# A graph network on one core: one table of block numbers, its own semaphores for one store of the first pass, and buffers doubled by turn in two stages

## The chip, the cores and the metric

The kernel runs on one core of one Trainium2 chip. The metric is the device time of one launch in microseconds, median of several runs. The core's engines are TensorE (PE in the rows, its weight loads PEld), VectorE (DVE), ScalarE (ACT), GpSimd (POOL) and SyncE (SP), which only issues DMAs; a q behind a name is the engine's instruction queue. The engines run side by side and meet at semaphores.

## What is computed

A graph of 3125 nodes (16 features) with 103125 directed edges, sorted by `dst`, runs through four parts, each added to x and followed by a layer norm (the norms and the small node matrices are left out here):

```python
# 1, first part: rows of x gathered by dst and summed by src
out = segment_sum(x[dst][dst], src)
# 2, sheaf: a two-layer map of (x[src], x[dst]) and of (x[dst], x[src]) gives a reflector for either end
F_s, F_d = householder(reflection(xs, xd)), householder(reflection(xd, xs))
L_sd = -einsum('eki,ekj->eij', F_s, F_d)
out = relu(x - add_at(src, coef * L_sd @ xd) - add_at(dst, coef * L_sd.T @ xs))
# 3, two graph convolutions: out[d] += (x @ W)[s] * dinv[s] * dinv[d]
# 4, egnn, 4 layers of width 128
ef = silu(silu(concat(h[row], h[col], edge_attr) @ w1 + b1) @ w2 + b2) * edge_mask
agg = segment_sum(ef, row)
h = (h + silu(concat(h, agg) @ n1) @ n2) * node_mask
```

## The kernel before

Nodes are cut into 25 blocks of 125 (`BLOCKS`, `BN`). A first stage, `sort_edges`, gives every edge a slot, so that the slots of a tile of 256 belong to few blocks. A turn is 4 tiles (`GROUP`), 8 columns of 128 slots (`NS`), and there are 107 turns (`TURNS`). Of a turn's four tiles two are "pure" in their groups of 64 slots (`CPT` = 4 chunks each) and two are mixed. TensorE must know to which block each tile and each chunk belongs: `sort_edges` writes the numbers into two tables in SBUF, `tile_block` (4 a turn) and `dst_block` (8 a turn), and every stage loads them into TensorE's registers (TENSOR_LOAD in the rows) and uses them as offsets of its matmul operands.

All edge stages are loops over the 107 turns, two turns to a loop body, so that buffers may alternate (`b` is 0 or 1). Order between engines is only by semaphores; within an engine it is the order of the code. The stages run one after another:

- `first_pass`. VectorE (L754 to L783) builds a turn's one-hot matrices `hots[b]`, SyncE stores them (L707, 625 KB). TensorE (L823 to L839) transposes them and the edge attributes into four PSUM banks, ScalarE (L901) copies these to `ohT_sb`, `odT_sb`, `atT_sb` and `pairs`, SyncE stores the first three (L710). TensorE also sums rows of y (L815) and degrees (L845, L848); GpSimd (L725, L731) gathers the rows for the mixed tiles, four gathers a turn. All four stores of a buffer count on the semaphore `stored[b]`, and both VectorE and ScalarE wait for all four of two turns ago before they overwrite. TensorE loads block numbers (L808, L809) in the middle of a turn.
- `sheaf_edges`. For each tile TensorE (`hidden`, L1153 to L1161) multiplies the stored one-hots with the node rows and adds the rows that GpSimd gathered (`gather_half`, L113 to L126: a copy of 4 indices, then 4 gathers, twice a turn). `idx` and `rows` have one buffer each, by half turn; GpSimd may refill a half when TensorE (`z_done`) and ScalarE (`x_in`) have read it, in the previous turn. ScalarE, TensorE and VectorE compute reflectors and messages, TensorE sums them two turns later (`sums`).
- `conv_edges`, called twice. SyncE loads the one-hots `ohT` in two halves (L1494), each into the place of the previous turn's half, and `one_hots_dst` (L1498). TensorE fetches rows (`fetch`, L1533), ScalarE and VectorE spread them (L1583, L1609, L1613), TensorE sums (`sums`, L1543, L1549). A turn on TensorE is fetch(i,0), sums(i-1,1), fetch(i,1), sums(i,0); the block numbers are loaded inside sums(i,0) and after sums(i-1,1).
- `egnn`, 4 layers, each with the same loop. A half turn on TensorE begins with L1876; matmuls of three steps are interleaved by `one_step` over eight s. It loads the tile numbers (L1854) in the first half at s = 3 and the chunk numbers (L1857) in the second half at s = 3.

## Time and profile before

| | us |
|---|---|
| runs before | 8620.22, 8630.42, 8634.17 |
| median | 8630.42 |
| profiled execution, its time | 8641.27 |
| profiled execution, its span | 8639.5 |
| TensorE busy | 6870.9 (80%) |
| VectorE busy | 4568.7 (53%) |
| ScalarE busy | 2919.2 (34%) |
| GpSimd busy | 4065.5 (47%) |

The span runs from the first to the last instruction of the profiled execution; its time has 1.8 us more around it. Busy times are sums over all stages. The mean granted clock of TensorE is 0.941 of full speed. A stretch or a group of instructions is read by its own rows; these follow after the change.

### The profile page before, as it was taken

The page shows a single profiled execution, that of the slowest core. Times are in us where ns is not written, and L with a number is a line of the kernel's source. Part 1 is how long each engine was busy: PE and PEld are TensorE (multiplying, and loading weights), DVE is VectorE, ACT ScalarE, POOL GpSimd, SP SyncE. Part 2 cuts the span into 40 slices and gives each one's busy share as a digit, 9 for nine tenths or more (in the row PEclk, how much of TensorE's full clock was granted, in tenths as well). Part 3 has the DMA queues.
Part 4 walks back from the last instruction along what each step waited for, and adds up shares of the span by engine and source line. Part 5 has one row for each costly group of instructions (what it writes and reads, how often), then busy time and mean ns, then how long its engine had stood idle before and what let it go on. Part 6 is the DMA issues. An engine that isn't in the chain of part 4 may idle for free. (4 is left out here: it accounts for less than half of the span.)

```text
span 8639.5 us, 220986 instructions
## 1 busy us (share of the span) xinstructions
PE 6870.9 (80%) x59081; PEld 5438.1 (63%) x59082; DVE 4568.7 (53%) x13691; ACT 2919.2 (34%) x6193; POOL 4065.5 (47%) x4594
## 2 busy tenths in 40 slices
PE   1666555666668888887887869998999899989998
PEld 1444444666646666664444448886888788878887
DVE  6555554444456666665555554445444544554454
ACT  3111112444422222222222224444444444444443
POOL 1777774444447677660000005553555355535553
PEclk9999999999977778788999989999999999999999
DMA  1000003443434333343434433333333333333333
GB/s 36 4 4 4 4 4 107 117 116 115 115 83 114 110 110 112 110 113 95 126 114 119 126 97 98 97 97 73 97 97 97 72 99 96 97 72 99 97 97 66
DMA packets 607354, 757.12 MB, mean 88 GB/s; under 512 B 127745, under 2 KB 492028, under 8 KB 606916
## 3 DMA queue, kind: packets, MB, share of 16 engines
q1 hardware_dynamic: 484836, 570.59, 21.8%
q0 software_dynamic: 122464, 185.93, 10.6%
q8 instruction: 19, 0.31, 0.0%
q14 instruction: 35, 0.29, 0.0%
HBM read 621.42 MB, written 134.70 MB: 88 GB/s over the span
## 5 line engine op out<-in xcount | busy, mean ns | idle before, releaser
L1815 POOL DMA_INDIRECT egnn_rows_gathered<-egnn_table_of_dst,egnn_index_buf x1712 | 1650.3, 964 | 754.2 <-issue 418.1
L1900 PE MATMUL egnn_feature_psum<-egnn_edge_w,egnn_hidden 128*128 128x128 f32 x6848 | 1339.8, 277 | 0.3
L1904 PE MATMUL egnn_sum_psum<-egnn_one_hot_weighted,egnn_edge_features 128*128 128x125 f32 x6848 | 1311.2, 274 | 1.5 <-DVEq L2110 1.5
L1861 PE MATMUL egnn_hidden_psum<-egnn_one_hot_chunk,egnn_rows_of_src_parts 125*128 125x256 bf16 x5136 | 1247.8, 277 | 0.0
L1996 ACT ACTIVATE egnn_hidden<-egnn_hidden_psum,egnn_biases 128x512 f32<-128x512 f32 x856 | 588.8, 688 | 1651.3 <-PE egnn_feature_psum L1900 1632.9
L2091 DVE TENSOR_TENSOR egnn_sums<-egnn_sums,egnn_sum_psum 128x125 f32 x1712 | 488.1, 285 | 1203.4 <-PE egnn_sum_psum L1904 1058.5
L1809 POOL COPY egnn_index_buf<-kept_slot_records 128x4 int32 (+1 forms) x428 | 80.1, 187 | 2176.9 <-DMA egnn_table_of_dst<-egnn_rows_of_dst 1497.1
L126 POOL DMA_INDIRECT heaf_edges_rows_gathered<-sheaf_table_of_dst,sheaf_edges_index_buf x856 | 904.4, 1057 | 377.3 <-issue 183.1
L1900 PEld LDWEIGHTS egnn_feature_psum<-egnn_edge_w,egnn_hidden 128*128 128x128 f32 x6848 | 1041.3, 192 | 38.7 <-issue 1.5
L2081 DVE TENSOR_SCALAR egnn_one_hot_weighted<-kept_iota,egnn_turn_records 128x125 f32<-128x125 f32 x3424 | 979.1, 367 | 141.1 <-DVE egnn_sums L2091 87.7
L1904 PEld LDWEIGHTS egnn_sum_psum<-egnn_one_hot_weighted,egnn_edge_features 128*128 128x128 f32 x6848 | 1035.4, 192 | 2.2 <-ACT egnn_feature_psum L2001 2.2
L354 POOL DMA_INDIRECT slot_table<-sort_edges_record_buf,sort_edges_row_buf x806 | 850.1, 1055 | 390.4 <-issue 236.5
L1543 PE MATMUL _edges_sum_of_pairs_psum<-conv_edges_rows_by_block,nv_edges_one_hot_dst_low 128*125 128x400 f32 x1712 | 771.1, 552 | 143.0 <-DVE conv_edges_rows_by_block L1613 108.4
L1866 PE MATMUL egnn_hidden_psum<-egnn_one_hot_dst_chunk,egnn_rows_of_dst_parts 125*128 125x64 bf16 x10272 | 883.7, 193 | 0.0
L1866 PEld LDWEIGHTS egnn_hidden_psum<-egnn_one_hot_dst_chunk,egnn_rows_of_dst_parts 125*128 x10272 | 811.7, 99 | 36.1
L1861 PEld LDWEIGHTS egnn_hidden_psum<-egnn_one_hot_chunk,egnn_rows_of_src_parts 125*128 x5136 | 469.8, 102 | 208.6 <-issue 196.7
L1182 PE MATMUL eaf_edges_block_sum_psum<-_edges_messages_by_block,af_edges_one_hot_dst_low 128*125 128x400 f32 x856 | 527.3, 706 | 3.5 <-DVE heaf_edges_message_parts L1358 3.5
L2001 ACT COPY egnn_feature_psum<-egnn_b_everywhere 128x512 f32<-128x512 f32 x856 | 504.9, 590 | 27.2
L1999 ACT ACTIVATE egnn_edge_features<-egnn_feature_psum 128x512 f32<-128x512 f32 x856 | 504.5, 589 | 3.4 <-PE egnn_feature_psum L1900 3.4
L731 POOL DMA_INDIRECT first_pass_y_gathered<-y_table,first_pass_index_buf x428 | 416.7, 974 | 188.0 <-issue 103.3
L1871 PE MATMUL egnn_hidden_psum<-kept_ident,egnn_rows_gathered 128*128 128x128 f32 x1712 | 500.1, 292 | 1.6 <-DMA egnn_rows_gathered<-egnn_table_of_dst,egnn_index_buf 1.6
L1613 DVE TENSOR_TENSOR conv_edges_rows_by_block<-conv_edges_rows,v_edges_one_hot_dst_high 128x400 f32<-128x400 f32 x856 | 454.1, 572 | 33.2
(385 smaller groups left out, 11997.3 us busy)
## 6 DMA issues: line engine op xcount, KB each, us to landing
egnn_one_hot_chunk<-one_hot_src_T SPq DMA_DIRECT2D x856, 125.0 KB
conv_edges_one_hots_dst<-one_hots SPq DMA_DIRECT2D x214, 375.0 KB, 3.2
one_hots<-first_pass_one_hots SPq DMA_DIRECT2D x107, 625.0 KB
sheaf_edges_one_hots<-one_hots SPq DMA_DIRECT2D x107, 625.0 KB, 4.1
conv_edges_one_hot_chunk<-one_hot_src_T SPq DMA_DIRECT2D x428, 125.0 KB
egnn_one_hot_dst_chunk<-one_hot_dst_T SPq DMA_DIRECT2D x856, 62.5 KB
egnn_attr_chunk<-attr_parts_T SPq DMA_DIRECT2D x856, 36.0 KB
egnn_rows_gathered<-egnn_table_of_dst,egnn_index_buf POOLq DMA_INDIRECT x1712
```

The costliest lines, as they stand in the source:

```text
L126: gp.indirect_dma_start(rows[:, s, :], None, table, bass.IndirectOffsetOnAxis(ap=idx[:, s:s + 1], axis=0)).then_inc(gathered[u], 16)
L354: gp.indirect_dma_start(m.slots, bass.IndirectOffsetOnAxis(ap=row_buf[:, h, j:j + 1], axis=0), rec_buf[:, h, j, :], None).then_inc(scatter ...
L1182: nc.tensor.matmul(psP[0:BN, MIXED], dlo[b][:, u, s, :], wide[b][:, u, s, :, :].rearrange("p b f -> p (b f)"), start=False, stop=False, sk ...
L1543: nc.tensor.matmul(psP[0:BN, MIXED], dlo[:, u, s, :], wide[:, u, s, :, :].rearrange("p b f -> p (b f)"), start=False, stop=False, skip_gro ...
L1815: gp.indirect_dma_start(q_got[b][:, u, s, :], None, m.tab3, bass.IndirectOffsetOnAxis(ap=idx[b][:, u, s:s + 1], axis=0))\
L1861: return nc.tensor.matmul(psZ[u][:, v * TILE:(v + 1) * TILE], flat(rows[:, bass.ds(blk[t], 1), k, :]), ohT[b][:, t * TILE:(t + 1) * TILE], ...
L1866: nc.tensor.matmul(psZ[u][:, c * GSZ:(c + 1) * GSZ], flat(rows_d[:, bass.ds(dblk[u * CPT + c], 1), k, :]), odT[b][:, u * TILE + c * GSZ:u ...
L1900: return nc.tensor.matmul(psY[u][:, s * HID:(s + 1) * HID], hid[:, u, s * P:(s + 1) * P], w_2[:, :], start=False, stop=(s == SUBW - 1), sk ...
L1904: return nc.tensor.matmul(psS[u][:, s // SUBS * BN:(s // SUBS + 1) * BN], ef[:, 2 * b + u, s, :], oh[:, 2 * b + u, s, :], start=(s % SUBS ...
L1996: return nc.scalar.activation(hid[:, u, :], psZ[u][:, 0:WIDE], ACT.Silu, bias=biases[:, 0:1])
L2001: return nc.scalar.copy(psY[u][:, 0:WIDE], b2_all[:, :])
L2081: last = nc.vector.tensor_scalar(oh[:, 2 * b + u, s, :], m.iota[:, 1:BN + 1], r[:, W_REL:W_REL + 1], r[:, W_EW:W_EW + 1], ALU.is_equal, AL ...
```

## The change

1. `first_pass`. The hots store counts on new semaphores `hots_out[b]`; SyncE issues it for turn i + 1 before it waits for ScalarE's copies of turn i. VectorE waits for `hots_out[b]` alone, ScalarE for the other three stores. TensorE loads a turn's block numbers at the head of that turn.
2. The two tables become one, `blocks`, with 12 numbers a turn (`TURN_BLOCKS`), and TensorE loads all 12 with one instruction, except in the sheaf stage, where the source side still loads the first 4 by themselves and the sums load 12. VectorE's load in the egnn stays at 4. The end of `sort_edges` writes the numbers in the new layout.
3. `sheaf_edges`. `idx` and `rows` are doubled by turn; GpSimd copies 8 indices and gathers 8 times, and waits for the readers of two turns ago.
4. `conv_edges`. `ohT` is doubled by turn and loaded whole (250 KB) once `fetched` of two turns ago is there. The load of 12 stands inside sums(i,0).
5. `egnn`. The load of 12 stands in the first half at s = 3; there is none in the second half.

```diff
+def load_blocks(eng, m, i, regs):
+
+    eng.load(regs, m.blocks[0:1, bass.ds(i * TURN_BLOCKS, len(regs))])
...
+def block_registers(eng, name, n=TURN_BLOCKS):
+
+    return [[eng.alloc_register(f"{name}_block{b}{k}") for k in range(n)] for b in range(2)]
...
+            link(V.memset(m.blocks[:, TURNS * TURN_BLOCKS:], 0))
+            of_turn = m.blocks[:, 0:TURNS * TURN_BLOCKS].rearrange("o (t w) -> o t w", w=TURN_BLOCKS)
+            of_tile = of_turn[:, :, 0:GROUP].rearrange("o t (u v) -> o t u v", v=2)
...
+            def keep_hots(i, b):
+                sp.wait_ge(hot_ready, i + 1)
+                sp.dma_start(of_turn(m.hots, i), hots[b][:, :, :].rearrange("p q f -> p (q f)")).then_inc(hots_out[b], 16)
+
             def turn(i, b, n):
-                sp.wait_ge(hot_ready, i + 1)
-                sp.dma_start(of_turn(m.hots, i), hots[b][:, :, :].rearrange("p q f -> p (q f)")).then_inc(stored[b], 16)
+                if not isinstance(i, int) or i < TURNS - 1:
+                    keep_hots(i + 1, 1 - b)
                 sp.wait_ge(copied, i * 8 + 12)
                 for table, own in ((m.ohT, ohT_sb), (m.odT, odT_sb), (m.atT, atT_sb)):
                     sp.dma_start(of_turn(table, i), own[b][:, :]).then_inc(stored[b], 16)
 
-            in_turns(sp, turn)
-            sp.wait_ge(stored0, 64 * ((TURNS + 1) // 2))
-            sp.wait_ge(stored1, 64 * (TURNS // 2))
+            keep_hots(0, 0)
+            turn(0, 0, 0)
+            turn(1, 1, 0)
+            with sp.Fori(0, (TURNS - 3) // 2) as k:
+                turn(k * 2 + 2, 0, None)
+                turn(k * 2 + 3, 1, None)
+            turn(TURNS - 1, 0, None)
+            for b, uses in ((0, (TURNS + 1) // 2), (1, TURNS // 2)):
+                sp.wait_ge(stored[b], 48 * uses)
+                sp.wait_ge(hots_out[b], 16 * uses)
...
-                    dve.wait_ge(stored[b], n * 64)
+                    dve.wait_ge(hots_out[b], n * 16)
...
             def turn(i, b, n):
+                load_blocks(pe, m, i, regs[b])
                 pe.wait_ge(hot_ready, i + 1)
                 for u in range(2):
                     turn_over(i, u, b)
@@ -871,13 +874,9 @@
                         pair_sums(i, 0, b)
                     elif not isinstance(i, int) or i >= 1:
                         pair_sums(i - 1, 1, 1 - b)
-                        load_blocks(i + 1, 1 - b)
-                    else:
-                        load_blocks(1, 1)
                     degrees(u, b)
                     mixed_sums(u, b, n).then_inc(summed, 1)
 
-            load_blocks(0, 0)
             in_turns(pe, turn)
...
-                    act.wait_ge(stored[b], n * 64)
+                    act.wait_ge(stored[b], n * 48)
...
-        idx = sb(nc, ctx, "index_buf", [P, NS], I32)
-        rows = sb(nc, ctx, "rows_gathered", [P, NS, T1W])
+        idx = [sb(nc, ctx, f"index_buf{b}", [P, NS], I32) for b in range(2)]
+        rows = [sb(nc, ctx, f"rows_gathered{b}", [P, NS, T1W]) for b in range(2)]
...
-            with gp.Fori(0, TURNS) as i:
-                for h in range(2):
-                    gather_half(nc, gp, m, i, h, idx, rows, m.tab1, gathered, (z_done, x_in), idx_ready)
+
+            def turn(i, b):
+                if not isinstance(i, int):
+                    gp.wait_ge(z_done, (i - 2) * GROUP + (GROUP + GROUP))
+                    gp.wait_ge(x_in, (i - 2) * GROUP + (GROUP + GROUP))
+                    gp.sem_inc(m.pool_steps, 1)
+                nc.gpsimd.tensor_copy(idx[b][:, :], (m.meta[:, i * NS:(i + 1) * NS, W_DST] if isinstance(i, int) else
+                                                     m.meta[:, bass.ds(i * NS, NS), W_DST]).bitcast(I32)).then_inc(idx_ready, 1)
+                gp.wait_ge(idx_ready, i + 1)
+                gp.sem_inc(m.pool_steps, 1)
+                for s in range(NS):
+                    gp.indirect_dma_start(rows[b][:, s, :], None, m.tab1,
+                                          bass.IndirectOffsetOnAxis(ap=idx[b][:, s:s + 1], axis=0)).then_inc(gathered[b][s // SUBS], 16)
+
+            turn(0, 0)
+            turn(1, 1)
+            with gp.Fori(0, (TURNS - 3) // 2) as k:
+                turn(k * 2 + 2, 0)
+                turn(k * 2 + 3, 1)
+            gp.wait_ge(z_done, (TURNS - 3) * GROUP + (GROUP + GROUP))
+            gp.wait_ge(x_in, (TURNS - 3) * GROUP + (GROUP + GROUP))
+            turn(TURNS - 1, 0)
...
-                pe.wait_ge(gathered[u], i * 32 + 32)
+                pe.wait_ge(gathered[b][u], n * 32 + 32)
...
-                hidden(i, 2, blk[2])
-                load_src(i + 1, 1 - b)
+                    sums(1, 0, sb_, sum_blk)
+                hidden(i, 2, blk[2], b, n)
+                load_blocks(pe, m, i + 1, regs[1 - b])
                 reflectors(i, 1)
-                hidden(i, 3, blk[3])
+                hidden(i, 3, blk[3], b, n)
                 if summing or (isinstance(i, int) and i == 2):
-                    load_sums(j + 1 if summing else 0, 1 - sb_ if summing else 0)
+                    load_blocks(pe, m, j + 1 if summing else 0, sum_regs[1 - sb_ if summing else 0])
                 reflectors(i, 2)
...
-        ohT = sb(nc, ctx, "one_hot_chunk", [BN, GROUP * TILE], BF16)
+        ohT = [sb(nc, ctx, f"one_hot_chunk{b}", [BN, GROUP * TILE], BF16) for b in range(2)]
...
-                for u in range(2):
-                    sp.wait_ge(fetched, i * 2 + (u + 1))
-                    cols = slice(u * 2 * TILE, (u + 1) * 2 * TILE)
-                    sp.dma_start(ohT[:, cols], m.ohT[one, :, cols].rearrange("o p c -> (o p) c")).then_inc(chunk_in[u], 16)
-                    if u == 0:
-                        if not isinstance(i, int) or i >= 2:
-                            sp.wait_ge(summed, (i - 2) * 2 + 4)
-                        sp.dma_start(hots[b][:, :, :].rearrange("p q f -> p (q f)"),
-                                     m.hots[one, :, NS * BN:HOTS * BN].rearrange("o p c -> (o p) c")).then_inc(hots_in[b], 16)
+                if not isinstance(i, int) or i >= 2:
+                    sp.wait_ge(fetched, (i - 2) * 2 + 4)
+                sp.dma_start(ohT[b][:, :], m.ohT[one, :, :].rearrange("o p c -> (o p) c")).then_inc(chunk_in[b], 16)
+                if not isinstance(i, int) or i >= 2:
+                    sp.wait_ge(summed, (i - 2) * 2 + 4)
+                sp.dma_start(hots[b][:, :, :].rearrange("p q f -> p (q f)"),
+                             m.hots[one, :, NS * BN:HOTS * BN].rearrange("o p c -> (o p) c")).then_inc(hots_in[b], 16)
...
-                pe.wait_ge(chunk_in[u], i * 16 + 16)
+                pe.wait_ge(chunk_in[b], n * 16 + 16)
...
-                    if s == 1 and load is not None:
-                        load(i + 1, 1 - b)
+                    if s == 1 and load:
+                        load_blocks(pe, m, i + 1, regs[1 - b])
...
-                fetch(i, 0, b)
+                fetch(i, 0, b, n)
                 if not first:
                     sums(i - 1, 1, 1 - b)
-                    load_dst(i + 1, 1 - b)
-                fetch(i, 1, b)
-                sums(i, 0, b, load_src)
-                if first:
-                    load_dst(1, 1)
-
-            load_src(0, 0)
-            load_dst(0, 0)
+                fetch(i, 1, b, n)
+                sums(i, 0, b, load=True)
+
+            load_blocks(pe, m, 0, regs[0])
...
                         if z and u == 0 and s == 3:
-                            load_src_blocks(i + 1, 1 - b)
-                        if z and u == 1 and s == 3:
-                            load_dst_blocks(i + 1, 1 - b)
+                            load_blocks(pe, m, i + 1, regs[1 - b])
...
-                    blk[:] = [pe.snap(r, min_val=0, max_val=BLOCKS - 1) for r in regs[b]]
-                    dblk[:] = [pe.snap(r, min_val=0, max_val=BLOCKS - 1) for r in dst_regs[b]]
+                    both = bounded(pe, regs[b])
+                    blk[:], dblk[:] = both[0:GROUP], both[GROUP:]
```

How instructions stand on TensorE in the first pass's loop, from the sums of the first half of a turn on, before. L815 are the sums of rows (those that wait for a gathered semaphore are of mixed tiles), L845 and L848 degrees, ISA are register instructions:

```order
L815 ISA
L815 MATMUL first_pass_sum_psum<-first_pass_y_rows,first_pass_edges_of_chunks 125x51
L808 TENSOR_LOAD kept_tile_block
L809 TENSOR_LOAD kept_dst_block_of_chunk
L845 MATMUL first_pass_sum_psum<-first_pass_one_hot_dst_high,first_pass_one_hots 125x25 x4
L848 MATMUL first_pass_sum_psum<-first_pass_one_hot_dst_high,first_pass_one_hots 125x25 x2
L815 ISA [waits first_pass_gathered10]
L815 MATMUL first_pass_sum_psum<-first_pass_y_gathered,first_pass_one_hots 125x51 x2
```

After, from the degrees of the second half to the head of the next turn (L817, L847 and L850 are the old L815, L845 and L848, L825 the old L823):

```order
L847 MATMUL first_pass_sum_psum<-first_pass_one_hot_dst_high,first_pass_one_hots 125x25 x4
L850 MATMUL first_pass_sum_psum<-first_pass_one_hot_dst_high,first_pass_one_hots 125x25 x2
L817 ISA [waits first_pass_gathered11]
L817 MATMUL first_pass_sum_psum<-first_pass_y_gathered,first_pass_one_hots 125x51 x2
L167 TENSOR_LOAD t_blocks_of_tiles_and_chunks
L825 MATMUL first_pass_one_hot_T_psum<-kept_ident_bf,first_pass_one_hots 125x128 [waits first_pass_copied,first_pass_hot_ready]
L825 MATMUL first_pass_one_hot_T_psum<-kept_ident_bf,first_pass_one_hots 125x128 x3
```

The two loads in mid-turn, ahead of the degrees, became one at the head of the turn, ahead of the wait for VectorE's hot_ready.

GpSimd's loop of the sheaf stage before, one turn (the waits at its head are for the readers of the buffer):

```order
L120 ISA [waits sheaf_edges_z_done,sheaf_edges_x_dst_in]
L120 COPY sheaf_edges_index_buf<-kept_slot_records 128x4
L122 ISA
L126 DMA sheaf_edges_rows_gathered<-sheaf_table_of_dst,sheaf_edges_index_buf 128x145 [waits sheaf_edges_idx_ready]
L126 DMA sheaf_edges_rows_gathered<-sheaf_table_of_dst,sheaf_edges_index_buf 128x145 x3
L118 REGISTER_ALU
L120 ISA [waits sheaf_edges_z_done,sheaf_edges_x_dst_in]
L120 COPY sheaf_edges_index_buf<-kept_slot_records 128x4
L122 REGISTER_ALU
L126 DMA sheaf_edges_rows_gathered<-sheaf_table_of_dst,sheaf_edges_index_buf 128x145 [waits sheaf_edges_idx_ready]
L126 DMA sheaf_edges_rows_gathered<-sheaf_table_of_dst,sheaf_edges_index_buf 128x145 x3
```

After, one turn (L1119 and L1124 are the old L120 and L126):

```order
L1119 ISA [waits sheaf_edges_z_done,sheaf_edges_x_dst_in]
L1119 COPY sheaf_edges_index_buf<-kept_slot_records 128x8
L1121 REGISTER_ALU
L1124 DMA sheaf_edges_rows_gathered<-sheaf_table_of_dst,sheaf_edges_index_buf 128x145 [waits sheaf_edges_idx_ready]
L1124 DMA sheaf_edges_rows_gathered<-sheaf_table_of_dst,sheaf_edges_index_buf 128x145 x7
L1116 ISA
```

One copy of 8 indices and one wait stand ahead of 8 gathers, where two copies and two waits stood ahead of 4 each; the body now holds two turns.

TensorE in the egnn, the end of a loop body's first turn's second half and the head of the next turn, before (L1861, L1866 and L1876 fill the hidden sums, L1900 the features, L1904 the sums by block; the egnn's semaphores are printed by the names of earlier stages that had the same numbers):

```order
L1861 ISA
L1861 MATMUL egnn_hidden_psum<-egnn_one_hot_chunk,egnn_rows_of_src_parts 128x256
L1857 TENSOR_LOAD kept_dst_block_of_chunk
L1900 MATMUL egnn_feature_psum<-egnn_edge_w,egnn_hidden 128x128
L1904 MATMUL egnn_sum_psum<-egnn_one_hot_weighted,egnn_edge_features 128x125
L1743 UNCONDITIONAL_BRANCH
L1743 ISA
L1935 ISA
L1911 REGISTER_ALU
L1913 ISA [waits sort_edges_picked]
L1915 ISA [waits sort_edges_looked]
L1876 MATMUL egnn_hidden_psum<-egnn_attr_chunk,egnn_edge_w_attr_parts 128x512 [waits sort_edges_act_records]
```

The same place after (L1848, L1863, L1887, L1891 are the old L1861, L1876, L1900, L1904), and in a second piece the first half of a turn:

```order
L1848 ISA
L1848 MATMUL egnn_hidden_psum<-egnn_one_hot_chunk,egnn_rows_of_src_parts 128x256
L1887 MATMUL egnn_feature_psum<-egnn_edge_w,egnn_hidden 128x128
L1891 MATMUL egnn_sum_psum<-egnn_one_hot_weighted,egnn_edge_features 128x125
L1737 UNCONDITIONAL_BRANCH
L1737 ISA
L171 ISA
L1898 REGISTER_ALU
L1900 ISA [waits sort_edges_pair_ready]
L1902 ISA [waits sort_edges_prefixed]
L1863 MATMUL egnn_hidden_psum<-egnn_attr_chunk,egnn_edge_w_attr_parts 128x512 [waits sort_edges_looked]
```

```order
L1848 ISA
L1848 MATMUL egnn_hidden_psum<-egnn_one_hot_chunk,egnn_rows_of_src_parts 128x256
L167 ISA
L167 TENSOR_LOAD t_blocks_of_tiles_and_chunks
L1887 MATMUL egnn_feature_psum<-egnn_edge_w,egnn_hidden 128x128
```

The load of 8 at the end of the second half is gone; in the first half a load of 12 stands where one of 4 stood.

## Rows read from the trace of the kernel before

**Rows 1.** Busy time by stretch (first pass, sheaf, first convolution, egnn), columns named first.
```profile
core 0: us, PE busy (x) PEld busy (x) DVE busy (x) ACT busy (x) POOL busy (x), PEclk, DMA share, GB/s
1360.00:2410.00 1050.00, 726.05 (x5949) 649.29 (x5950) 491.63 (x1372) 428.77 (x851) 437.64 (x530) 1.00 0.43 117
2500.00:3900.00 1400.00, 1165.02 (x7097) 863.94 (x7096) 894.30 (x3037) 370.31 (x1258) 981.80 (x1050) 0.78 0.40 112
3990.00:4520.00 530.00, 441.48 (x2497) 257.91 (x2495) 294.05 (x830) 133.60 (x414) 0.00 (x0) 0.99 0.42 124
...
5300.00:5900.00 600.00, 577.59 (x5967) 501.47 (x5965) 298.34 (x1047) 284.18 (x483) 326.05 (x404) 1.00 0.34 97
```

**Rows 2.** One line's starts: duration min/median/max ns, first and last start us, shapes.
```profile
L763 DVE TENSOR_TENSOR first_pass_one_hots<-kept_iota,first_pass_turn_records x107: 1199/1200/1202, 1352.4 to 2403.4; 128x1000 bf16<-128x1000 f32 x107
...
L1301 DVE TENSOR_REDUCE sheaf_edges_x_src_dst<-sheaf_edges_x_src_psum x214: 357/364/372, 2497.4 to 3914.9; 128x68 f32<-128x204 f32 x107
...
L1876 PE MATMUL egnn_hidden_psum<-egnn_attr_chunk,egnn_edge_w_attr_parts x161: 383/385/387, 5301.4 to 5896.5; 36*128 36x512 bf16 x161
```

**Rows 3.** Waits, first pass, 1500 to 2300 us: total us, times, longest us.
```profile
DVE first_pass_turn_records L754 <- DMA attr_parts_T<-first_pass_attr_partsT: 397.3, 80, 6.3
POOL first_pass_index_buf L725 <- PE first_pass_sum_psum L815: 323.1, 81, 4.3
...
PE first_pass_sum_psum L845 <- issue: 177.9, 82, 2.6
...
PE irst_pass_one_hot_T_psum L823 <- DVEq L783: 69.6, 81, 2.0
```

**Rows 4.** Timeline, first pass: start us, us, engine, line, operation, idle before.
```profile
1860.99 0.68 PE L823 MATMUL irst_pass_one_hot_T_psum<-kept_ident_bf,first_pass_one_hots 128*125 128x128 bf16 x4 [0.96 <-DVEq L783]
...
1862.99 0.57 PE L815 MATMUL first_pass_sum_psum<-first_pass_y_rows,rst_pass_edges_of_chunks 125*125 x4
...
1865.55 0.20 DVE L754 COPY first_pass_turn_records<-kept_slot_records 128x80 f32 x1 [4.76 <-DMA attr_parts_T<-first_pass_attr_partsT]
...
1865.59 0.57 PE L845 MATMUL first_pass_sum_psum<-st_pass_one_hot_dst_high,first_pass_one_hots 128*125 128x25 bf16 x4 [2.03 <-issue]
...
1869.46 0.39 PE L815 MATMUL first_pass_sum_psum<-first_pass_y_gathered,first_pass_one_hots 128*125 128x51 bf16 x2
...
1870.26 0.27 DVE L781 COPY first_pass_attr_parts<-first_pass_attr_parts 128x96 bf16<-128x96 bf16 x2
```

**Rows 5.** Loads of block numbers by table: duration min/median/max ns, first and last start.
```profile
L1854 PEldq TENSOR_LOAD <-kept_tile_block x432: 330/334/347, 5172.9 to 8572.5; - x144
...
L808 PEldq TENSOR_LOAD <-kept_tile_block x108: 340/1626/1934, 1359.6 to 2409.2; - x108
...
L1857 PEldq TENSOR_LOAD <-kept_dst_block_of_chunk x432: 587/592/612, 5173.3 to 8575.6; - x144
...
L809 PEldq TENSOR_LOAD <-kept_dst_block_of_chunk x108: 586/1652/3016, 1360.2 to 2409.9; - x108
```

**Rows 6.** Sheaf, 2600 to 3800 us: two groups of GpSimd, one wait of TensorE.
```profile
L126 POOL DMA_INDIRECT heaf_edges_rows_gathered<-sheaf_table_of_dst,sheaf_edges_index_buf x719 | 762.0, 1060 | 318.4 <-issue 156.2 <-POOL sheaf_edges_index_buf L120 141.8 <-PE sheaf_edges_x_src_psum L1161 12.5
...
L120 POOL COPY sheaf_edges_index_buf<-kept_slot_records 128x4 int32 x180 | 80.5, 447 | 39.0 <-ACT sheaf_edges_x_dst L1265 38.3
...
PE sheaf_edges_hidden_psum L1157 <- DMA heaf_edges_rows_gathered<-sheaf_table_of_dst,sheaf_edges_index_buf: 123.9, 84, 3.5
```

**Rows 7.** First convolution: two waits, 3990 to 4520 us, and one timeline row.
```profile
ACT nv_edges_one_hot_dst_low L1583 <- DMA conv_edges_one_hots_dst<-one_hots: 233.8, 83, 3.6
...
PE conv_edges_row_psum L1533 <- DMA conv_edges_one_hot_chunk<-one_hot_src_T: 18.5, 40, 1.1
...
4212.64 0.93 PE L1543 MATMUL _edges_sum_of_pairs_psum<-conv_edges_rows_by_block,nv_edges_one_hot_dst_low 128*125 128x400 f32 x2 [0.17 <-issue]
```

**Rows 8.** Waits, egnn, 5300 to 5900 us: TensorE at the head of a half turn.
```profile
PE egnn_hidden_psum L1876 <- issue: 20.2, 41, 0.5
```

**Rows 9.** Busy time while only a 125-partition store is under way.
```profile
1850.50:1852.40 1.90, 1.41 (x12) 1.28 (x12) 0.30 (x3) 0.69 (x2) 1.11 (x2) 1.00 0.32 80
```

144 lines of the change are left out of this document (56 added, 88 removed).

## The prediction

> **What bounds the kernel now.** The page says how busy the engines are over the whole span; I needed it by stage, since five loops with different limits share the run. So I read first the busy times by stretch [rows 1]. In the first pass (107 turns) TensorE is busy 726 of 1050 us, VectorE 492, ScalarE 429, GpSimd 438, and the DMA share is 0.43: nobody is full, so a loop of waits sets the turn. In the sheaf stage TensorE has 1165 of 1400 us at a granted clock of 0.78, GpSimd 982. In the convolutions TensorE has 441 of 530. In the egnn layers it has 578 of 600, at full clock.
>
> Then the length of a turn, from the first and last start of a line that runs once a turn, over 106 intervals [rows 2]: first pass (2403.4 − 1352.4)/106 = 9.915 us, sheaf (3914.9 − 2497.4)/106 = 13.37 us. L1876 runs twice a turn in the egnn: (5896.5 − 5301.4)/160 = 3.72 us a half, 14.88 us for the loop body of two turns, which runs 52 times a layer, 208 times in all.
>
> Then who waits, and for what. In 800 us of the first pass (81 turns) VectorE waits 397.3 us in L754, before it overwrites its turn's buffers, for the store of attr_parts_T to land: 5.0 us a turn [rows 3]. GpSimd waits 4.0 us a turn for TensorE's sums (it refills a buffer that these read). TensorE waits 2.2 us a turn at L845 for "issue" and 0.86 at L823 for VectorE. The timeline of one turn [rows 4] gives the chain: VectorE starts at 1865.55 when the stores of two turns ago have landed, is done at 1870.26 + 0.27 = 1870.53 (5.0 us), TensorE, which waited for it, starts, ScalarE copies behind TensorE, SyncE stores, and only when all four stores have landed may VectorE use that buffer again. The loop goes round once in two turns, 19.8 us.
>
> **First pass: semaphores, order of stores.** What VectorE overwrites is read by the hots store and by TensorE; the other three stores read ScalarE's copies. The new wait is for the hots store alone, and that is issued a turn earlier, before the wait for ScalarE's copies. So the 5.0 us wait goes, and VectorE's next limit is `summed` of two turns ago. What is late next? VectorE's work is 5.0 us a turn. ScalarE (429/1050 × 9.915 = 4.05 us busy a turn) now bears the wait for three stores; its loop is the old one of 19.8 us without VectorE's 5.0 and without TensorE's 2.0 at L845, under 12.8 us in two turns, 6.4 a turn. TensorE: from 1860.99 to 1863.56 (start of L815 at 1862.99 plus its 0.57) is 2.57 us, from L845 at 1865.59 to the end of the last L815 at 1869.85 is 4.26 us: 6.84 us a turn without its two waits [rows 4]. TensorE becomes the bound.
>
> Behind it stand the block-number loads. Before, two loads stand ahead of L845 and take 1626 and 1652 ns in the median while the stores read SBUF, against 340 and 586 at least [rows 5]; 3.28 us of loads showed as 2.03 us of idle TensorE [rows 4], so 1.25 us were hidden by matmuls already queued. After, one load stands at the head of the turn. If it takes 1.65 us, 0.4 shows: 6.84 + 0.4 = 7.25, and I take 7.3. Bounds: all hidden, 6.84; nothing hidden, 6.84 + 1.65 = 8.5. Term: (9.915 − 7.3) × 106 = **−277 us** (−326 to −150).
>
> **Price of a merged load.** Four registers 334 ns, eight 592 ns in quiet stages [rows 5], so 64.5 ns a register and 0.85 us for twelve; two loads were 0.926. By these rows merging itself saves 0.08 us a turn of TensorE's sequencer and some register arithmetic; what counts is where the load stands. The Trainium skill, "DMA: Bandwidth & Descriptors", section "Latency and other measured facts", gives a tensor_load a floor of about 600 ns; by it the merging would save a whole load, but the 334 ns row is below that floor, so it isn't used. The rule that speaks against the change stands beside the slower rival.
>
> **Sheaf: GpSimd double-buffered by turn.** GpSimd's turn from rows [rows 6]: a copy of indices 0.447, the wait of the first gather for it 141.8/179 = 0.79, gathers 1.06 each, 156.2/473 = 0.33 between gathers, and 38.3 us in 90 turns waiting for ScalarE (0.43). Before: 2 × (0.447 + 0.79) + 8 × 1.06 + 6 × 0.33 + 0.43 = 13.36 us, which is the turn: GpSimd is the bound, though its busy share is 0.70. After: 1.24 + 8.48 + 7 × 0.33 = 12.03 us, and the wait for two turns ago is long over. TensorE has 1165/1400 × 13.37 = 11.1 us of work at clock 0.78, which fits under 12.03 only just; it waits 123.9 us for gathered rows in the window [rows 6], 1.4 us a turn, and these waits should shrink. I take 12.1: (13.37 − 12.1) × 106 = **−135 us** (−142; above, if TensorE's slow stretches hold it at 13.0, −40).
>
> **Convolutions.** Their two-turn loop is closed by the load of one_hots_dst (ScalarE waits for it 233.8 us in 530, 2.25 us a turn) [rows 7], not by the chunk that is now doubled: TensorE's wait for the chunk is 18.5 us in 104 turns, 0.18 us a turn, and half of that or more lies beside the other wait. Against it, the load between sums(i,0) and sums(i,1) grows from 0.334 to 0.85, and TensorE already idles 0.17 us there for "issue" [rows 7], so nothing covers it. The loop passes it once in two turns: +0.26 us a turn. The eight-register load that goes stood behind the signal that the loop waits for. Net +0.15 × 214 turns = **+32 us** (−40 to +56).
>
> **Egnn.** TensorE starts each body late by 0.5 us: L1876 waits for "issue" 20.2 us in 41 times, about once a body, and 0.5 us at the longest [rows 8]. There the eight-register load stands last before the branch back. After, it is gone, and the half turn before carries 0.85 instead of 0.334. If only the sequencer's sum counts, a body gains 2 × 0.08 = 0.15 us (−31 us in 208); if all idle goes, 0.52 (−108 us, to 14.36); if the longer load stalls TensorE by the added 0.52 in both turns and 0.5 goes at the branch, it loses 0.5 (+108). I take 0.34: **−70 us**. VectorE's load there stays four registers. sort_edges' end changes by no more than a few small instructions: 0.
>
> **Sum.** −277 − 135 + 32 − 70 = −450. The profiled execution took 8641.27 us (span 8639.5), 10.9 over the median 8630.42; 8641 − 450 = 8191, less 11: **8180 us**.
>
> **The rivals.**
> (B) The first pass is only half freed. The load at the head of the turn meets the hots store and hides nothing, or the five engines that carry the 125-partition stores (share 0.32 at 80 GB/s while only such a store runs [rows 9]) hold the copies up: 250 KB and 125 KB at 80 GB/s are already 4.7 us a turn, before the hots. 8.5 us a turn: 8180 + 127 = 8307.
> (C) The twelve-register load stalls the egnn by as much as stated above: 8180 + 178 = 8358. For it: TensorE is 96% busy there, and its sequencer must have little lead. Against: the eight-register load hides at the end of every first turn of a body.
> (D) The sheaf stage stays with TensorE. Its clock of 0.78 means that parts run at 1.2 GHz, which makes 11.1 us of work more whenever it falls oftener. At 13.2 us a turn: 8180 + 117 = 8297.
> (F) The change doesn't do what it says: the hots store, queued behind the previous turn's three, lands as late as they did, and VectorE waits as before. First pass 0: 8457.
> (E) Slower than before: one load of twelve registers isn't 0.85 us but as slow as the contended ones, and everything behind it in TensorE's queue (all matmuls of that turn) waits. With L for its time, convolutions cost 107 × (L − 0.33), the egnn body is 13.03 + 2L (14.88 less 1.85 of loads): 208 × (2L − 1.85). With −277 and −135 the whole is 523 L − 832, so it decides from L = 1.59 us. With 3.0 us, the longest row [rows 5], it is +737: 9367. Against it: 432 loads of eight in the egnn lie between 587 and 612 ns. The Trainium skill, "Runtime: NRT & Kernel Launch", section "Instruction fetch mechanics", says that a TENSOR_LOAD takes some 200 ns a register; by that, L would be 2.4 us, and the same sum 9053. It says so of loads from HBM; the trace has 64.5 ns a register for this table in SBUF, and disagrees.
>
> **How the numbers follow.** Forecast as told, within ±80 us: 0.61. B 0.13, C 0.06, D 0.11, F 0.06, E 0.03. All but E are below 8613 (0.2% under the median, about what a measurement of this kernel can tell from no change): faster 0.96, same 0.01, slower 0.03. Downwards the bounds add 49 (first pass at 6.84), 38 (egnn at 14.36), 7 and 72, 166 in all if each came true; 120 of that is taken, so 8060. Upwards 8320 takes in B and D; C, F and E, 0.15 together, are left out, and some 0.04 below.
>
> **What would show it.** First pass: L754's wait for attr_parts_T gone, and the line that runs once a turn at intervals of 7.3 us; TensorE's idle at the head of the turn for the load, none at L845. Sheaf: intervals of 12.1, GpSimd's copies half as many, clock at 0.78 or over. Convolutions: TensorE's idle before the second sum 0.5 us longer, no wait for the chunk. Egnn: 14.5 us a body, no 0.5 us idle at its head. Wrong it would be above all through TensorE's sequencer, whose lead no row shows directly, and through the sheaf stage's clock.

## The result and the profile after

| | before | after |
|---|---|---|
| median, us | 8625.32 | 8205.41 |
| ratio (95% interval) | | 0.9506 (0.948 to 0.9533) |
| profiled execution's time, us | 8641.27 | 8197.35 |
| its span, us | 8639.5 | 8195.6 |
| TensorE's mean granted clock | 0.941 | 0.954 |

The forecast was 8180 us with a range of 8060 to 8320. One of the four runs after was slow (8748.12 us at a granted clock of 0.786): the median of 8205.41 holds it, the ratio compares fast runs alone (8184.96, 8197.35 and 8213.47). The four runs before are the three of the table above and one of 8612.08. The span is 443.9 us shorter. By stage, each from its first instruction to the start of TensorE's last in the trace (with the other engines' ends a stage is up to 3 us longer, in both kernels; the convolutions are taken from the first to the last of their edge loops):

| stage | before | after | difference | forecast |
|---|---|---|---|---|
| sort_edges | 1327.6 | 1327.6 | 0 | 0 |
| first pass | 1078.0 | 847.1 | −230.9 | −277 |
| sheaf | 1453.8 | 1290.0 | −163.8 | −135 |
| convolutions | 1128.4 | 1177.8 | +49.4 | +32 |
| egnn | 3472.3 | 3377.9 | −94.4 | −70 |

The differences add up to −439.7 us; the other 4 us lie outside these stages.

The busy times by stretch of the kernel after, in the order of [rows 1] (first pass, sheaf, first convolution, egnn):

```profile
core 0: us, PE busy (x) PEld busy (x) DVE busy (x) ACT busy (x) POOL busy (x), PEclk, DMA share, GB/s
1360.00:2170.00 810.00, 693.08 (x5904) 633.15 (x5904) 486.68 (x1366) 421.68 (x840) 523.48 (x530) 1.00 0.57 149
2300.00:3500.00 1200.00, 1026.85 (x6881) 769.89 (x6880) 867.83 (x2940) 357.50 (x1214) 896.73 (x914) 0.86 0.45 126
3600.00:4120.00 520.00, 408.75 (x2374) 240.21 (x2372) 279.83 (x792) 127.39 (x398) 0.00 (x0) 1.00 0.39 122
...
4950.00:5550.00 600.00, 587.85 (x6149) 508.14 (x6148) 308.88 (x1083) 292.96 (x498) 335.61 (x416) 1.00 0.35 100
```

In the first pass TensorE's share rose from 0.69 to 0.86, VectorE's from 0.47 to 0.60. In the sheaf stage the granted clock is 0.86 where it was 0.78.

The length of a turn comes from three lines that answer to [rows 2] (minimum, median and maximum duration in ns, then first and last start):

```profile
L773 DVE TENSOR_TENSOR first_pass_one_hots<-kept_iota,first_pass_turn_records x107: 1199/1200/1274, 1352.2 to 2167.7; 128x1000 bf16<-128x1000 f32 x107
```

```profile
L1311 DVE TENSOR_REDUCE sheaf_edges_x_src_dst<-sheaf_edges_x_src_psum x214: 359/365/372, 2264.9 to 3521.8; 128x68 f32<-128x204 f32 x107
```

```profile
L1863 PE MATMUL egnn_hidden_psum<-egnn_attr_chunk,egnn_edge_w_attr_parts x166: 386/387/387, 4951.6 to 5547.3; 36*128 36x512 bf16 x166
```

First pass (2167.7 − 1352.2)/106 = 7.69 us in the mean (the median turn takes 6.6, about every third 9 to 10), sheaf (3521.8 − 2264.9)/106 = 11.86 us, egnn (5547.3 − 4951.6)/165 = 3.61 us a half turn, 14.44 us a body.

The waits of the first pass, 1400 to 2100 us, some 92 turns (total us, times, longest), answer to [rows 3]:

```profile
DVE first_pass_turn_records L764 <- PE first_pass_sum_psum L817: 248.2, 92, 5.9
...
PE irst_pass_one_hot_T_psum L825 <- issue: 90.5, 32, 4.0
...
POOL first_pass_index_buf L735 <- PE first_pass_sum_psum L817: 78.3, 33, 3.6
```

VectorE no longer waits for a store but for TensorE's sums, 2.7 us a turn. TensorE's idle time at L845 is gone, and a new one stands at the head of a turn (L825): 90.5 us, but in 32 turns of 92 only, 2.8 us each. The timeline shows one such turn and two without (start, duration, idle time before):

```profile
1794.00 0.35 SPq L706 DMA_DIRECT2D one_hots<-first_pass_one_hots  x1
...
1794.68 0.26 SPq L713 DMA_DIRECT2D one_hot_src_T<-first_pass_one_hot_srcT  x1
...
1797.62 0.68 PE L825 MATMUL irst_pass_one_hot_T_psum<-kept_ident_bf,first_pass_one_hots 128*125 128x128 bf16 x4 [2.50 <-issue]
...
1804.12 0.67 PE L825 MATMUL irst_pass_one_hot_T_psum<-kept_ident_bf,first_pass_one_hots 128*125 128x128 bf16 x4
...
1804.56 0.20 DVE L764 COPY first_pass_turn_records<-kept_slot_records 128x80 f32 x1 [4.19 <-PE first_pass_sum_psum L817]
...
1810.60 0.67 PE L825 MATMUL irst_pass_one_hot_T_psum<-kept_ident_bf,first_pass_one_hots 128*125 128x128 bf16 x4
```

From 1797.62 to 1804.12 and from there to 1810.60 are turns of 6.50 and 6.48 us; ahead of the first TensorE stood still for 2.50 us. What it waited for is the load of twelve block numbers that began at 1794.81 and took 2.56 us, 0.8 us after SyncE had issued a hots store and 0.1 us after the next store. The loads of the stage (minimum, median, maximum in ns):

```profile
L167 PEldq TENSOR_LOAD <-ocks_of_tiles_and_chunks x101: 844/854/4079, 1359.6 to 2113.1; - x101
```

The median is 0.854 us, what the rows of quiet stages gave for twelve registers; the longest is 4.1 us. Of the 107 loads of the stage, 37 take over 1.3 us, mostly every third, and 31 of these 2.4 to 4.1 us.

GpSimd in the sheaf stage, 2400 to 3400 us, answers to [rows 6]:

```profile
L1124 POOL DMA_INDIRECT heaf_edges_rows_gathered<-sheaf_table_of_dst,sheaf_edges_index_buf x675 | 713.4, 1057 | 253.6 <-issue 183.9 <-POOL sheaf_edges_index_buf L1119 67.6 <-PE sheaf_edges_x_src_psum L1169 1.2
...
L1119 POOL COPY sheaf_edges_index_buf<-kept_slot_records 128x8 int32 x85 | 33.0, 388 | 0.3
```

The copy of eight takes 388 ns (four took 447), the first gather starts 67.6/85 = 0.80 us later, gathers take 1.057 us with 183.9/583 = 0.315 between them: 0.388 + 0.80 + 8 × 1.057 + 7 × 0.315 = 11.85 us, the turn's whole length.

Waits in the first convolution, 3600 to 4120 us, and in the egnn, 4950 to 5550 us:

```profile
ACT nv_edges_one_hot_dst_low L1577 <- DMA conv_edges_one_hots_dst<-one_hots: 209.9, 75, 3.2
...
PE conv_edges_row_psum L1531 <- issue: 25.6, 50, 0.5
PE _edges_sum_of_pairs_psum L1541 <- issue: 15.8, 94, 0.2
```

```profile
PE egnn_feature_psum L1887 <- issue: 12.2, 42, 0.3
```

In the convolution TensorE now waits for "issue" at L1531, 25.6 us in 50 times, 0.51 each: the added length of the load; before, that row was 0.2 us in all. Ahead of the second sum (L1541), where the prediction looked for it, the idle time is 0.17 us as before. The wait for the chunk, 18.5 us before, is gone. In the egnn the 20.2 us at the head of the body [rows 8] are gone, and 12.2 us stand in 42 bodies at L1887, the matmul behind the longer load.

### The profile page after: what moved, and what is told of

Same layout as the page of the kernel before. It is cut to its first block and busy times, and to the rows that moved or that the text cites. A ratio compares the mean times of both kernels' runs of the same rounds, so it can differ in the third digit from the quotient of the medians.

```text
span 8195.6 us, 217483 instructions
## 1 busy us (share of the span) xinstructions
PE 6684.9 (82%) x59081; PEld 5305.2 (65%) x59082; DVE 4568.2 (56%) x13690; ACT 2915.0 (36%) x6193; POOL 4095.2 (50%) x4487
## 5 line engine op out<-in xcount | busy, mean ns | idle before, releaser
L1887 PE MATMUL egnn_feature_psum<-egnn_edge_w,egnn_hidden 128*128 128x128 f32 x6848 | 1347.5, 278 | 61.8 <-issue 60.8
L1891 PE MATMUL egnn_sum_psum<-egnn_one_hot_weighted,egnn_edge_features 128*128 128x125 f32 x6848 | 1311.1, 274 | 1.5 <-DVEq L2095 1.5
L1848 PE MATMUL egnn_hidden_psum<-egnn_one_hot_chunk,egnn_rows_of_src_parts 125*128 125x256 bf16 x5136 | 1211.6, 276 | 0.0
L1887 PEld LDWEIGHTS egnn_feature_psum<-egnn_edge_w,egnn_hidden 128*128 128x128 f32 x6848 | 1036.7, 191 | 145.7 <-issue 117.6
L1124 POOL DMA_INDIRECT heaf_edges_rows_gathered<-sheaf_table_of_dst,sheaf_edges_index_buf x856 | 902.6, 1054 | 319.5 <-issue 231.5
L352 POOL DMA_INDIRECT slot_table<-sort_edges_record_buf,sort_edges_row_buf x806 | 850.1, 1055 | 390.3 <-issue 236.7
L1891 PEld LDWEIGHTS egnn_sum_psum<-egnn_one_hot_weighted,egnn_edge_features 128*128 128x128 f32 x6848 | 1035.3, 192 | 2.2 <-ACT egnn_feature_psum L1985 2.2
L1541 PE MATMUL _edges_sum_of_pairs_psum<-conv_edges_rows_by_block,nv_edges_one_hot_dst_low 128*125 128x400 f32 x1712 | 761.0, 546 | 184.4 <-DVE conv_edges_rows_by_block L1607 149.2
L1853 PEld LDWEIGHTS egnn_hidden_psum<-egnn_one_hot_dst_chunk,egnn_rows_of_dst_parts 125*128 x10272 | 791.9, 99 | 35.6
L741 POOL DMA_INDIRECT first_pass_y_gathered<-y_table,first_pass_index_buf x428 | 505.8, 1182 | 186.9 <-issue 101.8
L1848 PEld LDWEIGHTS egnn_hidden_psum<-egnn_one_hot_chunk,egnn_rows_of_src_parts 125*128 x5136 | 468.9, 103 | 196.5 <-issue 196.3
L1190 PE MATMUL eaf_edges_block_sum_psum<-_edges_messages_by_block,af_edges_one_hot_dst_low 128*125 128x400 f32 x856 | 477.7, 645 | 3.4 <-DVE heaf_edges_message_parts L1368 3.4
L1577 ACT CAST nv_edges_one_hot_dst_low<-conv_edges_one_hots_dst 128x250 f32<-128x250 bf16 x428 | 171.4, 401 | 856.6 <-DMA conv_edges_one_hots_dst<-one_hots 493.2
```

The lines of the kernel that those rows point to most:

```text
L352: gp.indirect_dma_start(m.slots, bass.IndirectOffsetOnAxis(ap=row_buf[:, h, j:j + 1], axis=0), rec_buf[:, h, j, :], None).then_inc(scatter ...
L741: gp.indirect_dma_start(yg[b][:, u, s, :], None, m.ytab, bass.IndirectOffsetOnAxis(ap=idx[b][:, u, s:s + 1], axis=0)).then_inc(gathered[b] ...
L1124: gp.indirect_dma_start(rows[b][:, s, :], None, m.tab1, bass.IndirectOffsetOnAxis(ap=idx[b][:, s:s + 1], axis=0)).then_inc(gathered[b][s / ...
L1541: nc.tensor.matmul(psP[0:BN, MIXED], dlo[:, u, s, :], wide[:, u, s, :, :].rearrange("p b f -> p (b f)"), start=False, stop=False, skip_gro ...
L1848: return nc.tensor.matmul(psZ[u][:, v * TILE:(v + 1) * TILE], flat(rows[:, bass.ds(blk[t], 1), k, :]), ohT[b][:, t * TILE:(t + 1) * TILE], ...
L1853: nc.tensor.matmul(psZ[u][:, c * GSZ:(c + 1) * GSZ], flat(rows_d[:, bass.ds(dblk[u * CPT + c], 1), k, :]), odT[b][:, u * TILE + c * GSZ:u ...
```

## The experiments

All stage times below are from the traces as in the table. Four kernels ran on one chip (semaphores alone, no loads, two copies, the convolutions' load behind the signal; the kernel before took 8643.37 us there), four on another (old order, mid-turn load, the egnn's split load, the kernel before with its loads moved; 8621.87), the rest on a third (8631.82, median of 9). All but the last two ran once. A stage whose code is the changed kernel's differs between these traces by itself: first pass 847 to 854 us, sheaf 1290 to 1302, convolutions 1174 to 1181, egnn 3376 to 3390. Differences of that size are not read, and the single stage says more than the whole run.

### What the semaphores give without the loads

```diff
 # the kernel before; its two tables and mid-turn loads stay
+            def keep_hots(i, b): ... .then_inc(hots_out[b], 16)
+                    keep_hots(i + 1, 1 - b)
-                    dve.wait_ge(stored[b], n * 64)
+                    dve.wait_ge(hots_out[b], n * 16)
-                    act.wait_ge(stored[b], n * 64)
+                    act.wait_ge(stored[b], n * 48)
```

> The kernel before with the first part of the change alone: own semaphores for the hots store, issued a turn earlier; two tables, two loads in the middle of a turn, everything else as before. Theory (the wait for all four stores was the limit): the first pass goes from 9.915 us a turn to between 7.3 and 8.6, since the two loads stay and can be slow, whole run 140 to 280 us under before. Rival (the place and the number of the loads made the gain): the first pass stays above 9.3 us a turn, whole run less than 65 us under before.

Measured: 8517.47 us, 125.9 under before. First pass 940.0 us, 138 less than before, other stages as before. Waits from 1450 to 2200 us, some 89 turns:

```profile
DVE first_pass_turn_records L766 <- PE first_pass_sum_psum L827: 326.9, 89, 3.8
...
PE first_pass_sum_psum L857 <- issue: 159.0, 89, 1.9
```

VectorE waits for TensorE now, so the semaphore did free it, and TensorE still idles 1.8 us a turn for the two loads. So of the 231 us of this stage 138 come with the semaphores and the new store order, and 93 with the single load at the head of the turn. A turn takes 8.54 us, inside the stated 7.3 to 8.6; the whole run came out 14 us short of the stated 140, since stages that were not touched took longer here (egnn 11 us, sheaf 6). The theory holds.

### The first pass without loads

```diff
             def turn(i, b, n):
-                load_blocks(pe, m, i, regs[b])
                 pe.wait_ge(hot_ready, i + 1)
...
+            for b in range(2):
+                load_blocks(pe, m, b, regs[b])
             in_turns(pe, turn)
```

> The changed kernel without the load of block numbers in the first pass's loop: the numbers of the first two turns are loaded once and used in all turns, so the sums go to other blocks; the work is otherwise the same. In the changed kernel 32 of 92 turns show TensorE idle for issue, 90.5 us in 700. Theory (TensorE is the bound and slow loads stall it): 6.5 us a turn in place of 7.69, whole run 105 to 130 us under the changed kernel. Rival (the loop of ScalarE and the three stores on few DMA engines is the bound and the idle time only shows it): 7.4 us a turn or more, less than 30 us gained.

Measured: 8129.76 us; the stage 767.4 us, 80 less than in the changed kernel, about 6.95 us a turn (starts of VectorE's L773, 1350.9 to 2087.8). Waits from 1400 to 2050 us, some 95 turns:

```profile
DVE first_pass_turn_records L764 <- PE first_pass_sum_psum L817: 183.6, 96, 3.9
...
ACT first_pass_one_hot_srcT L901 <- DMA attr_parts_T<-first_pass_attr_partsT: 56.3, 32, 3.0
...
PE first_pass_sum_psum L817 <- DMA first_pass_y_gathered<-y_table,first_pass_index_buf: 15.0, 18, 2.2
```

The loads cost 80 us of the changed kernel's first pass, less than the 105 forecast: without them a turn is 6.95 us and not 6.5, since ScalarE now waits for a store (56.3 us in 32 turns) and TensorE for gathered rows (15.0 us). The last turns, of up to 17 us, raise the mean; the median turn takes 6.59. So the theory holds for most, and the rival bound, stores on few DMA engines, stands only 0.45 us above TensorE's own turn.

### Old order of stores

```diff
-                if not isinstance(i, int) or i < TURNS - 1:
-                    keep_hots(i + 1, 1 - b)
+                sp.wait_ge(hot_ready, i + 1)
+                sp.dma_start(of_turn(m.hots, i), hots[b]...).then_inc(hots_out[b], 16)
                 sp.wait_ge(copied, i * 8 + 12)
```

> The changed kernel with the hots store's own semaphores, but issued in the old order: after the three other stores of the turn before, only then waiting for the turn's one-hots. First pass stage: 1078 us before, 847 in the changed kernel. Theory (the semaphore alone is what counts; the wait for hot_ready of a turn is over by then anyway): within 25 us of the changed kernel. Rival (the earlier place in SyncE's queue carries it, since the hots store would stand behind the wait for ScalarE's copies): 900 us or more.

Measured: 8140.59 us; the stage 794.6 us, 52 less than in the changed kernel. Neither theory said that. Waits from 1400 to 2050 us, some 93 turns:

```profile
DVE first_pass_turn_records L754 <- DMA one_hots<-first_pass_one_hots: 147.9, 74, 3.3
...
DVE first_pass_turn_records L754 <- PE first_pass_sum_psum L807: 53.5, 19, 5.2
...
PE irst_pass_one_hot_T_psum L815 <- issue: 34.6, 44, 3.9
```

VectorE does wait for the hots store again (147.9 us in 74 turns), but 2.0 us at a time, and TensorE doesn't wait for VectorE for it. TensorE's idle time at the head of the turn fell from 90.5 us in 92 turns to 34.6 in 93, and of 107 loads 8 are over 1.3 us where 37 were. The store is now issued about 4 to 5 us ahead of the load and the next stores only after its start. So with the load at the head of a turn the earlier place in SyncE's queue costs 52 us: it puts stores just ahead of TensorE's load. What the semaphores give with the old order and the two mid-turn loads, or the single load with one semaphore for all four stores, no run shows.

### The load in the middle of the turn

```diff
-                load_blocks(pe, m, i, regs[b])
                 pe.wait_ge(hot_ready, i + 1)
                 for u in range(2):
+                    if u:
+                        load_blocks(pe, m, i + 1, regs[1 - b])
                     turn_over(i, u, b)
```

> The changed kernel with the first pass's load of 12 moved to the head of the second half of a turn, for the turn that follows. In the changed kernel 37 of 107 loads take over 1.3 us (up to 4.1), those that start within 1.2 us after SyncE issued a hots store; the others take 0.85. Without loads the stage took 767 us against 847. Theory (a load is slow if stores were issued just ahead of it, and GpSimd and SyncE issue theirs around the head of a turn): fewer than 15 slow loads, stage at 770 to 800 us. Rival (in any place it meets some store, as the mid-turn loads of the kernel before did, 199 of 216 slow): as many slow loads as now or more, stage at 840 us or more.

Measured: 8235.99 us; the stage 885.9 us, 39 more than in the changed kernel. The rival holds. The row of the loads, and TensorE's wait from 1400 to 2050 us (82 turns):

```profile
L167 PEldq TENSOR_LOAD <-ocks_of_tiles_and_chunks x97: 865/2909/3619, 1358.7 to 2114.8; - x97
```

```profile
PE irst_pass_one_hot_T_psum L825 <- issue: 104.9, 82, 2.0
```

The median load takes 2.9 us, 102 of 108 over 1.3; SyncE had issued the last of its three stores 1.0 us ahead of it (median). In the changed kernel, over the 105 loads inside the loop, by the time since SyncE's last issue:

| since SyncE's last store | loads | over 1.3 us |
|---|---|---|
| under 1 us | 36 | 34 |
| 1.5 to 2 us | 3 | 2 |
| 2 us or more | 66 | 0 |

19 of the 66 quick ones started within 0.5 us after a gather issued by GpSimd, so gathers alone do not do it there. The expectation named the hots store; in 30 of the 37 slow loads one was issued within 1.2 us, but in most of them the store of one_hot_src_T also, 0.1 to 0.3 us ahead, and which of the two counts isn't told apart. The kernel before doesn't fit so simply: its second load starts some 2.7 us after the last store, right behind the first load, and still takes 1.65 us. That a load soon after SyncE's stores is slow is shown, by these counts and by the two runs that moved stores and load; whether it is their issue or their data is open.

### Two copies of four in the sheaf stage

```diff
-                nc.gpsimd.tensor_copy(idx[b][:, :], ...)   # 8 indices
-                gp.wait_ge(idx_ready, i + 1)
+                for h in range(2):
+                    nc.gpsimd.tensor_copy(idx[b][:, at:at + HALF], ...)   # 4 indices
+                    gp.wait_ge(idx_ready, i * 2 + (h + 1))
+                    # 4 gathers
```

> The changed kernel, with doubled buffers in the sheaf stage, but two copies of four indices a turn, each followed by its wait and four gathers. Theory (GpSimd's own sequence is the bound: a copy, 0.8 us until the first gather, gathers of 1.06 us with 0.31 between): 0.39 + 0.80 more and one gap of 0.31 less, 12.75 us a turn in place of 11.86, about 95 us slower than the changed kernel. Rival (what counted was that GpSimd need not wait for the readers; TensorE is the bound now): under 20 us slower.

Measured: 8307.25 us; sheaf 1388.1 us, 98.1 more than in the changed kernel. The turn's line and GpSimd's groups, 2400 to 3400 us:

```profile
L1313 DVE TENSOR_REDUCE sheaf_edges_x_src_dst<-sheaf_edges_x_src_psum x214: 359/366/372, 2266.2 to 3620.6; 128x68 f32<-128x204 f32 x107
```

```profile
L1126 POOL DMA_INDIRECT heaf_edges_rows_gathered<-sheaf_table_of_dst,sheaf_edges_index_buf x629 | 677.1, 1077 | 279.8 <-issue 151.2 <-POOL sheaf_edges_index_buf L1121 125.6 <-PE sheaf_edges_x_src_psum L1171 1.8
...
L1121 POOL COPY sheaf_edges_index_buf<-kept_slot_records 128x4 int32 x157 | 44.3, 282 | 1.0
```

(3620.6 − 2266.2)/106 = 12.78 us a turn, forecast 12.75. The buffers are doubled here and TensorE's work is the same, so what sets this stage is GpSimd's own sequence: the second copy with its wait costs 0.92 us a turn. TensorE's clock was 0.81 here against 0.86, with the same work in a longer turn. Of the 163.8 us, 98 come from having one copy a turn; the other 66 come with the doubling (no wait for ScalarE, copies of four at 282 ns where they took 447 before).

### The convolutions' load

```diff
-                    if s == 1 and load:
-                        load_blocks(pe, m, i + 1, regs[1 - b])
...
                     sums(i - 1, 1, 1 - b)
+                load_blocks(pe, m, i + 1, regs[1 - b])
                 fetch(i, 1, b, n)
```

> The changed kernel with the convolutions' load of 12 numbers moved from inside the first half's sums to after the second half's sums, behind the signal that SyncE waits for. The convolution stages took 1148.5 us before and 1196.4 in the changed kernel. Theory (the longer load lies on the two-turn loop): back to 1100 to 1150 us, 45 to 95 us under the changed kernel. Rival (the 250 KB chunk, issued ahead of one_hots_dst, delays its landing): 1180 us or more.

Measured: 8115.21 us; convolutions 1072.0 us by their edge loops, 106 less than in the changed kernel and 56 less than before. The rival is refuted, and the gain is more than the 45 to 95 us of the theory. Was the rest the doubled chunk? Two more kernels have the other two corners. The kernel before with both loads behind the signal:

> The kernel before with one edit: in the convolutions both loads stand after the second half's sums, behind the signal that SyncE waits for; chunks in halves, as before. The two convolutions took 1128 us before (by their edge loops), 1178 in the changed kernel, 1072 with the changed kernel's load moved out. Theory (any load between the two halves' sums lies on the loop, 0.33 us a turn before and 0.85 after, and the doubled chunk does nothing): 1055 to 1085 us. Rival (the doubled chunk gave the 56 us): 1120 us or more.

and the changed kernel with its load split, 4 numbers in the old place and 8 behind the signal:

> The changed kernel with the convolutions' loads split as before: 4 numbers inside the first half's sums, 8 behind the second half's; the chunk stays doubled. Known by the stages of the two convolutions: 1128 us before, 1122 with both loads moved out but single chunks, 1178 in the changed kernel, 1072 with the load out and doubled chunks. Theory (the price of a load between the halves goes with its length, once the chunk no longer holds SyncE's queue: 106 us for 0.85 us): 1072 + 106 x 0.334/0.85 = 1114 us. Rival (a short load is covered there, only the long one shows): 1072 to 1085 us.

Measured: 1122.0 and 1125.5 us (whole runs 8618.50 and 8167.31 us). The stage times alone would give a strange table, so I took the interval between every second issue of the one_hots_dst load, over both convolutions:

| | chunks in halves | doubled chunk |
|---|---|---|
| 4 numbers between the halves' sums | 10.04 (before) | 10.01 |
| none | 9.75 | 9.54 |
| 12 numbers | | 10.59 (after) |

These are medians of some 210 intervals, in us for two turns. The first column's lower cell has a mean of 10.14 against its median of 9.75, where the others' means lie 0.12 to 0.21 over their medians: the windows of that run's convolutions show the clock at 0.97,

```profile
3960.00:4490.00 530.00, 434.08 (x2507) 257.47 (x2507) 296.53 (x835) 135.51 (x418) 0.00 (x0) 0.97 0.42 126
4520.00:5060.00 540.00, 432.55 (x2533) 258.36 (x2534) 301.48 (x851) 136.83 (x424) 0.00 (x0) 0.97 0.42 127
```

where the other four kernels have 0.98 to 1.00. Of 206 of its intervals (without the first two of each convolution) 30 hold a stretch at 1.2 GHz, and these take 11.9 us in the mean; the other 176 take 9.77. So its stage total of 1122, against the 1055 to 1085 expected and 1072 with the doubled chunk, is too long by 22 us (107 × 0.21) that the doubled chunk does give, and by some 28 us that are left for the slow stretches: its theory, that the chunk does nothing, was wrong in part. Why the clock fell there is open. The split load's 1125.5 us stands 11 over the 1114 of its theory and refutes its rival. By the medians a load between the two halves costs about its own length once in two turns: 4 numbers (0.33 us) 0.29 and 0.47, the step from 4 to 12 numbers (0.52 us) 0.58. The doubled chunk gives 0.03 us while the short load is on the loop and 0.21 when it is not: its gain was hidden behind the load. ScalarE's wait for one_hots_dst still closes the loop in the fastest of them, 241.5 us in a window of 500:

```profile
ACT nv_edges_one_hot_dst_low L1576 <- DMA conv_edges_one_hots_dst<-one_hots: 241.5, 88, 3.7
```

### The egnn's load

```diff
-                            load_blocks(pe, m, i + 1, regs[1 - b])
+                            load_blocks(pe, m, i + 1, regs[1 - b][0:GROUP])
+                        if z and u == 1 and s == 3:
+                            pe.load(regs[1 - b][GROUP:], ...)   # 8 numbers
```

> The changed kernel with the egnn's load split again, 4 numbers in the first half of a turn and 8 in the second, in the places of the kernel before. Theory (the gain there came from freeing the end of the loop body, against some idle time for the longer load in the first half): the egnn stage returns from 3378 to about 3472 us, 14.88 us a body. Rival (the gain came from fewer register instructions or from neighbouring code): below 3420 us.

Measured: 8296.88 us; the stage 3479.0 us, 101 more than in the changed kernel and within 7 of what it took before, as the theory said. TensorE's wait at the head of the body is back, 4950 to 5550 us:

```profile
PE egnn_hidden_psum L1863 <- issue: 20.8, 41, 0.5
```

The other way, the whole load in the first step of the second half:

```diff
-                        if z and u == 0 and s == 3:
+                        if z and u == 1 and s == 0:
                             load_blocks(pe, m, i + 1, regs[1 - b])
```

> The changed kernel with the egnn's load of 12 moved from the last step of a turn's first half to the first step of its second half. The stage took 3378 us, 14.44 us a body, with one idle time of 0.27 us in the half turn after the branch back. Theory (TensorE's sequencer is behind after the branch and has caught up a little later): that idle time goes, stage 3300 to 3350 us. Rival (the sequencer is as full in the one place as in the other, its instructions' sum is the bound): within 15 us of 3378.

Measured: 8218.92 us; the stage 3382.2 us, and the idle time almost the same:

```profile
PE egnn_feature_psum L1887 <- issue: 9.4, 42, 0.2
```

So the rival holds: one place is as good as the other. The split load had put back two things at once, a load just ahead of the branch and the number of instructions, so its run alone doesn't tell them apart. The traces do. They hold every instruction of TensorE's own sequencer (register instructions, loads, semaphores, branch), and in the egnn these follow one another without a stop. From one branch back to the next, means over 200 bodies in four layers:

| kernel | body, us | instructions | loads among them | time of all instructions, us | sum of the pauses, us |
|---|---|---|---|---|---|
| before | 14.90 | 98 | 4 | 7.24 | 7.66 |
| split load | 14.93 | 98 | 4 | 7.24 | 7.70 |
| changed | 14.45 | 94 | 2 | 6.99 | 7.45 |
| load in second half | 14.44 | 94 | 2 | 6.99 | 7.45 |

No pause is over 0.13 us, but in at most five of the 200 bodies of a kernel; in 700 us of the changed kernel's first pass 675 pauses are longer and make up 300 us. A half turn without a load takes TensorE 3.47 us in the changed kernel, 13.9 for four, so its matmuls would be done sooner. What sets the body in both kernels is thus the sequencer's list of instructions, and the change gains by shortening it: two loads and two register instructions fewer (0.25 us, of which 0.15 are the loads' own time) and the pauses behind four instructions (0.20 us), 0.45 in all. The load's place moves only where TensorE's idle time is seen. No run took out register instructions alone.

### The edits together

The old store order and the convolutions' load behind the signal in one kernel, and the same with the egnn's load in the second half:

> The changed kernel with two edits together that were tried alone: the hots store issued in the old order (first pass 795 us in place of 847) and the convolutions' load behind the signal (1072 in place of 1178). Theory (the stages run one after another and do not meet): the gains add, 8205 - 52 - 106 = 8047 us. Rival (the first pass's gain was luck of that execution): 8100 us.

> The two edits of the run before and the egnn's load in the second half. Theory: 8047 less what the egnn edit gains by itself, 7970 to 8020 us. Rival (the egnn is bound by its sequencer's sum): 8047 us, no difference from the kernel without it.

Measured: 8049.73 us median (8046.78 to 8057.03), ratio to the kernel before 0.9324 (0.9309 to 0.9338); and 8058.32 us (8041.98 to 8061.96), ratio 0.9323 (0.9309 to 0.9338). The gains of stages add up, near the forecast of 8047 (which started from the median of 8205; from the 8197.35 of the profiled execution it would have been 8039), and the egnn edit brings nothing that these runs can tell. By the ratios to the kernel before, 0.9324 against 0.9506, the first of the two takes 1.9% less than the changed kernel.

## Why the prediction was right

**Direction and size.** The sum was −450 us, the spans differ by 443.9. Every term has the right sign, and the bounds of three of the four hold. That the sum is right to 6 us is luck: the terms miss by 46, 29, 17 and 24 us, 116 together, and all but 10 of it cancels.

**First pass, mechanism right, one term mis-sized.** That the wait for four stores goes and TensorE becomes the bound is shown by the waits after and by the run with semaphores alone. "6.84 us a turn without its two waits" (its terms give 6.83) was too long: undisturbed turns take 6.48. The step that failed is "if it takes 1.65 us, 0.4 shows". The load isn't 1.65 us each time; it is 0.85 in two turns of three, unseen, and mostly 2.4 to 4.1 in the third, and then most of it shows: 0.98 us a turn in the mean. I had taken the median of loads in one place of the turn for the price in another place. Rival B's first half (the load meets the hots store) was thus partly true, at 7.69 us in place of 8.5. And the prediction took the earlier hots store for free; it costs 52 us. With the old order the stage is 283 us shorter than before, 6 from the forecast 277.

**Price of a merged load.** 0.85 us was forecast from 64.5 ns a register; the median is 0.854. Rival E is refuted: behind the first pass no load of twelve takes over 0.89 us, under its 1.59. The Trainium skill, "Runtime: NRT & Kernel Launch", section "Instruction fetch mechanics", states about 200 ns a register; by estimate that is 2.4 us for twelve, and the trace, with 0.85 for this table in SBUF, disagrees.

**Sheaf, right and a little small.** The forecast of 12.03 us as GpSimd's sum used the copy at 447 ns and gaps of 0.33; measured are 388 ns and 0.315, which gives 11.85 and is the turn. "I take 12.1" added a margin for TensorE that wasn't needed: the clock was 0.86 where it had been 0.78, against rival D. The lower bound of −142 us was too tight, since it held the rows of before to be fixed.

**Convolutions.** The load on the two-turn loop was forecast at +0.26 us a turn and is (10.59 − 10.01)/2 = 0.29. The credit of 0.11 for the doubled chunk was wrong: beside a load on the loop it gives 0.03/2. By these medians the two convolutions would be 107 × 0.55 = 59 us longer. The stages show 49, since the kernel before has stretches at 1.2 GHz in 11 of 206 intervals and the changed kernel in none.

**Egnn, sign right, mechanism half right.** −94 in place of −70, which was a value between two accounts and not the sum of one. The 0.5 us at the head of each body went, as named, and the longer load shows 12.2/42 = 0.29 us elsewhere; that leaves 0.21 us a body, and 0.45 were gained. The account that holds is the one given first, "if only the sequencer's sum counts", but it was mis-sized: "a body gains 2 × 0.08 = 0.15 us" took in only the loads' own time and left out two register instructions and the pauses behind four instructions, 0.3 us more. Rival C (the stall moves and doubles; by its own terms 0.54 us a body and +112, not 0.5 and +108) didn't come true.

**F**, that the hots store lands as late as the others did, is refuted: VectorE's wait for stores went from 5.0 us a turn to almost none.

One description ahead of the prediction was wrong without weight in it: `one_step` runs over four s, not eight, so s = 3 is the last step of a half turn.

## What to carry to other kernels

Give each reader of a buffer its own semaphore, and wait for those alone; here that was worth 138 us together with an earlier issue of the store, and the earlier issue made a small register load elsewhere slow and could be left out once that load stood at the head of the turn. Where an engine's sequencer issues without a pause, count its instructions: fewer of them are worth more than a better place for one. A load of registers between two steps of a loop that engines close together costs about its length. Move it behind the signal that the loop waits for before doubling buffers, since the doubling's gain may be hidden behind it. And where an engine with a low busy share sets a stage, add up its instructions with the gaps between them: 0.70 busy was a full GpSimd.

## What the runs showed of the hardware that I had not expected

A load of twelve registers from SBUF takes 0.85 us in quiet, but 2.4 to 4.1 us (and 2.9 in the median of the mid-turn kernel) when SyncE issued stores within about a microsecond ahead of it. TensorE's sequencer was the bound of the egnn, at 94 to 98 instructions of its own in 14.4 to 14.9 us. GpSimd's gathers in the first pass took 974 ns in the mean before and 1182 after, while the stretch's traffic rose from 117 to 149 GB/s; their median stayed (958 and 962), so it is a part of them that slowed. A copy of eight indices on GpSimd took 388 ns and one of four 282 in the kernels with doubled buffers, against 447 for four before.
